# Second message layer: node half of the update in the upper banks, attribute products among the first messages, the second block's turned rows taken earlier

## The diff under test

The node half of W3 goes to banks 4 to 7 in place of 0 to 3, and no longer waits for the first `add_attr`; VectorE takes its four parts alternately with `add_attr(0, s)`. The attribute products of block 1 wait for those parts, since they use the same banks. Eight products of a zero tile follow (`keep_going`). The attribute products of block 2 move from behind the messages of block 0 to between them, as in all later blocks. On VectorE `attr_low(4)` moves ahead of the message inputs of block 0, and `take_turned(1, s)` moves from behind the second mish of block 0 to ahead of it.

```diff
--- before.py
+++ after.py
@@ -1429,7 +1429,7 @@
             def known_part(m):
 
                 dve.wait_ge(mish_g, m + 1)
-                dve.tensor_scalar(known[:, m, :], bank[m][:, 0:NODES], b3c[:, m:m + 1], None, ALU.add).then_inc(m_in, 1)
+                dve.tensor_scalar(known[:, m, :], bank[4 + m][:, 0:NODES], b3c[:, m:m + 1], None, ALU.add).then_inc(m_in, 1)
 
             def mish_out(tile):
 
@@ -1450,11 +1450,10 @@
                 for t in range(NT):
                     table_row(w * NT + t)
                 attr_low(1 + w)
+            dve.wait_ge(rows0_written[0], 32 * NT)
             for s in range(SUB):
+                known_part(s)
                 add_attr(0, s)
-            dve.wait_ge(rows0_written[0], 32 * NT)
-            for m in range(KT):
-                known_part(m)
             for s in range(SUB):
                 mish_out(("z", 0, s))
             attr_low(3)
@@ -1463,10 +1462,12 @@
             for i in range(NB + 1):
                 z_in, z_out, m_now = i + 2 < NB, i + 1 < NB, i < NB
                 for s in range(SUB):
-                    if m_now:
+                    if m_now and i != 1:
                         take_turned(i, s)
                 if z_in:
                     add_attr(i + 2, 0)
+                if i == 0:
+                    attr_low(4)
                 for s in range(SUB):
                     if i >= 1:
                         message_low(i - 1, s)
@@ -1482,8 +1483,9 @@
                         message_onehot(i - 1, s)
                 if m_now:
                     mish_input(("m", i, SUB - 1))
-                if i == 0:
-                    attr_low(4)
+                for s in range(SUB):
+                    if i == 0:
+                        take_turned(1, s)
                 if i + 5 <= NB:
                     attr_low(i + 5)
                 if m_now:
@@ -2144,10 +2146,12 @@
             arrived("w3", 0)
             arrived("w3", 1)
             for m in range(KT):
-                pe.wait_ge(z_sum, ET + m + 1)
-                product(bank[m][:, 0:NODES], lambda k: weight(("w3",), k)[:, m * P:(m + 1) * P], lambda k: xT[:, k, :], KT, mish_g)
+                product(bank[4 + m][:, 0:NODES], lambda k: weight(("w3",), k)[:, m * P:(m + 1) * P], lambda k: xT[:, k, :], KT, mish_g)
             for s in range(SUB):
+                pe.wait_ge(m_in, s + 1)
                 attr_product(1, s)
+            pe.wait_ge(z_sum, ET + 1)
+            keep_going(8, at=0)
             arrived("w2", 0)
             arrived("w2", 1)
             for i in range(NB + 1):
@@ -2155,13 +2159,10 @@
                     if i < NB:
                         turn_hidden(i, s)
                 for s in range(SUB):
-                    if 0 < i and i + 2 < NB:
+                    if i + 2 < NB:
                         attr_product(i + 2, s)
                     if i < NB:
                         message(i, s)
-                for s in range(SUB):
-                    if i == 0:
-                        attr_product(2, s)
                 for s in range(SUB):
                     if i >= 1:
                         aggregate(i - 1, s)
```

## The computation

```python
def mish(x):
    return x * jnp.tanh(jax.nn.softplus(x))

# x: 384 x 512, edge_attr: 6144 x 64
edge_feat = jnp.concatenate([x[src], x[dst], edge_attr], axis=-1)
h = mish(edge_feat @ W1 + b1)              # 6144 x 512
messages = mish(h @ W2 + b2)               # 6144 x 512
agg = jax.ops.segment_sum(messages, dst, num_segments=384)
u = mish(jnp.concatenate([x, agg], axis=-1) @ W3 + b3)
out = u @ W4 + b4
y = x + out                                # then a layer norm with gamma, beta
```

## The kernel as it stood

| | |
|---|---|
| median of three runs | 1713.12 us |
| profiled execution | 1720.29 us, span 1718.4 us |
| TensorE busy over the span | 1502.1 us (87%) |
| VectorE, ScalarE, GpSimd busy | 848.4, 582.7, 414.8 us |
| mean granted TensorE clock | 0.944 |
| the chain that ended last, by engine | PE 58%, DVE 17%, issue 10%, DMA 6%, POOL 5%, ACT 4% |

### One profiled run, no edit

One profiled execution on the slowest core, in us unless ns is written; L12 is line 12 of the kernel. 1 busy time (PEld: TensorE's weight loads), 2 busy tenths in 40 slices (PEclk: granted clock), 3 DMA queues, 4 the chain that ended last, 5 costly groups with the idle time before them and its releaser, 6 DMA issues.

```text
span 1718.4 us, 18366 instructions
## 1 busy us (share of the span) xinstructions
PE 1502.1 (87%) x6053; PEld 909.8 (53%) x6054; DVE 848.4 (49%) x1776; ACT 582.7 (34%) x1260; POOL 414.8 (24%) x354
## 2 busy tenths in 40 slices
PE   6999789969899998869999997588876999898999
PEld 3455445747676665435555554355444654674444
DVE  2487664852212113246776653877485422771442
ACT  1155441601111011257777752444062210431000
POOL 1467773000000000552544200233100000740100
PEclk9999999969999999879999998899977999999999
DMA  9897774314666433753544200223001244640122
GB/s 326 317 339 233 219 239 150 122 31 156 212 224 215 147 126 104 189 125 62 111 96 113 50 0 25 92 74 128 0 0 37 74 171 164 209 117 25 49 75 91
DMA packets 117801, 225.06 MB, mean 131 GB/s; under 512 B 13392, under 2 KB 56016, under 8 KB 116960
## 3 DMA queue, kind: packets, MB, share of 16 engines
q1 hardware_dynamic: 78192, 117.03, 20.1%
q0 software_dynamic: 29952, 88.30, 18.6%
q10 hardware_dynamic: 9584, 18.79, 3.2%
HBM read 205.79 MB, written 18.28 MB: 130 GB/s over the span
## 4 chain that ended last, share of the span: by engine, by line
PE 58%; DVE 17%; issue 10%; DMA 6%; POOL 5%; ACT 4%; SPq 0%; DVEq 0%; ACTq 0%; POOLq 0%
PE bank L1794 19%; PE bank L2048 8%; PE bank L2351 5%; PE bank L2061 4%; PE bank L2308 4%; PE bank L1952 3%; PE bank L1846 2%; POOL edge_rows L634 2%; PE bank L2082 2%; DVE work L1439 1%; DVE stats L1059 1%; PE bank L1894 1%; DMA edge_rows<-edge_destination_rows,dstc 1%; DMA edge_rows<-pair_logits_odd 1%; PE bank L1943 1%
## 5 line engine op out<-in xcount | busy, mean ns | idle before, releaser
L615 POOL TENSOR_TENSOR rstd<-varp,half 128x1 f32<-128x1 f32 x36 | 29.0, 805 | 794.9 <-DVE varp L1061 794.9
L1794 PE MATMUL bank<-wring,hold 128*128 128x512 f32 x384 | 176.8, 608 | 16.9 <-DVE hold L1409 16.9
L1794 PE MATMUL bank<-wring,xT 128*128 128x512 f32 x288 | 128.6, 606 | 7.0 <-DMA wring<-in_L_gnn_Ww 3.6
L1794 PEld LDWEIGHTS bank<-wring,hold 128*128 128x128 f32 x384 | 73.7, 195 | 99.6 <-issue 75.8
L1354 DVE SCALAR_TENSOR_TENSOR big<-bank,b1e,big 128x128 f32<-128x128 f32 (+1 forms) x64 | 24.5, 383 | 154.7 <-ACT big L821 154.7
L767 ACT ACTIVATE leak<-bank 128x512 f32<-128x512 f32 x96 | 52.1, 595 | 142.5 <-PE bank L1943 142.5
L1794 PEld LDWEIGHTS bank<-wring,xT 128*128 128x128 f32 x288 | 55.7, 195 | 76.8 <-issue 72.8
L1952 PE MATMUL bank<-leak,wsel 128*8 128x256 f32 x384 | 94.5, 403 | 0.4 <-DVE logit L1133 0.4
L1767 PE MATMUL bank<-iota,zeros 128*128 128x384 f32 x262 | 88.0, 495 | 0.0
L2351 PE MATMUL bank<-wring,xT 128*128 128x512 f32 x192 | 87.6, 603 | 0.0
L669 POOL DMA_INDIRECT ring<-message_destination_rows,dstc x48 | 80.7, 1680 | 15.7 <-issue 14.3
(11 more groups left out here) (343 smaller groups left out, 3175.8 us busy)
## 6 DMA issues: line engine op xcount, KB each, us to landing
wring<-in_L_ffn_W SPq DMA_DIRECT2D x64, 512.0 KB, 4.8
more<-in_L_ffn_W SPq DMA_DIRECT2D x48, 512.0 KB, 5.8
wring<-in_L_ffn_experts SPq DMA_DIRECT2D x16, 512.0 KB, 4.4
wring<-in_L_gnn_W SPq DMA_DIRECT2D x12, 512.0 KB, 5.4
pair_logits<-leak ACTq DMA_DIRECT2D x3, 1536.0 KB, 12.0
pair_logits_odd<-leak ACTq DMA_DIRECT2D x3, 1536.0 KB, 14.3
big<-pair_logits SPq DMA_DIRECT2D x3, 1536.0 KB, 6.4
edge_rows<-pair_logits_odd SPq DMA_DIRECT2D x3, 1536.0 KB, 9.9
```

Of the source, the lines that this page charges most:

```text
L1794: last = pe.matmul(out, lhs(k), rhs(k), start=(k == 0), stop=(k == n - 1))
```

## Forecast, written ahead of the run

TensorE was taken to bound the message stage from the third block on. Block 1's messages 18.5 us sooner, less some 3 us of waits, plus about 1.7 us of half clock: about 17 us off, 1696.5 us (1690 to 1704).

## Timing with the edit

The edit saved 0.94% of the run time.

The changed kernel takes 1700.47 us (median of 9 runs, 1694.81 to 1706.28), the kernel before 1717.15 us (9 runs). The medians lie 16.7 us apart. The ratio is 0.9906, so 0.9% off, with a 95% interval of 0.9884 to 0.9929. The profiled execution has a span of 1698.5 us against 1718.4 us.

A forecast was written before the change was run, and what follows sets the result against it.

The forecast's parts named there:

- the prediction's sum: Message stage: about 17 us off in all, kept to the end, giving 1696.5 us.
- the new order of the attribute work: Block 2's attribute products go ahead between block 0's messages, freeing the buffer of attributes some 25 us sooner; no separate size.
- both waits: VectorE's 15.64 us before 752.72 and ScalarE's wait for the attribute load ended at 766.35; both were to go.
- The early copy of the second block's turned rows: Taken straight after block 0's message inputs; with the other pieces, block 1's messages begin near 753.5 instead of 772.10, 18.5 us.
- TensorE's waits for VectorE: Third block's mish work is late, so the second and third attribute products wait some 3 us for VectorE.
- the half clock at the start of these messages: At the start of block 1's messages the half clock should go too, about 1.7 us gained.
- The node half in the idle time: Before the first messages: fills TensorE's 7.33 us of idleness; messages start at 732.5 instead of 735.34, 3 us.
- The eight zero products: Ahead of the first messages: about 5 us of work that fits in TensorE's wait.
- The gain was kept to the end: Later blocks: the gain stays, because they are bound by TensorE.
- 24.90 us for a block: From the third block on: TensorE is busy for 24.40 of 24.90 us of a block.

## Afterwards

### Why the prediction's sum was right and one of its steps wrong

**The main cause is the new order of the attribute work.** Before the change, VectorE's next instruction was an addition that needed the third block's attribute product, and TensorE made that product only behind all of the first block's messages. VectorE stood 15.64 us for it, with the mish work of the first two blocks behind it, and the load of the next attributes, which waited for VectorE to free the one buffer, then held ScalarE for 3.19 us more. With this order alone put into the kernel before, the stage of the second layer fell from 350.39 to 337.03 us, 13.4 of the 16.8 us; with the order alone put back into the changed kernel, the stage grew by 11.5 us and the kernel took 1709.6 us, against 1717.16 us for the kernel before. Up to the start of the third block's turning, where the whole change brought 16.1 us, it is 12.1 and 11.9 us, about three quarters. The subtraction that frees the buffer is a part of that: put back alone it cost the stage 3.7 us. The attribute products were not moved by themselves, so their share, some 8 us, is only the difference. The prediction named both waits and was right in them (it had the buffer free 25 us sooner, and it was 22.7 us), but gave this piece no size of its own.

The Trainium skill, "Trainium Kernel Development and Optimization", section Best Practices, advises double-buffering to overlap DMA with compute. No run here has a second attribute buffer; what the traces show is the cost of the one buffer: ScalarE stood 3.47 us for the load when the buffer came free late, and not at all when it came free early.

**The early copy of the second block's turned rows: right in direction, lumped with the rest.** The prediction took the start of the second block's messages from 772.10 to near 753.5 us, 18.5 us sooner. Measured from the last table copy it was 18.8 us sooner. It charged some 3 us for TensorE's waits for VectorE after that; they were 2.52 and 1.39 us, 0.9 us more together. It gave back about 1.7 us for the half clock at the start of these messages; the first tile went from 5.21 to 3.60 us, 1.6 us. By itself the early copy is worth 3.8 to 3.9 us (stage of 337.03 against 333.23 us, and of 337.56 against 333.63 us). It takes no work from VectorE, whose first addition for the fourth block came only 2.1 us sooner; in place of 5.87 us in which TensorE stood it leaves 2.52 and 1.39 us, and the tile behind the wait takes 3.60 us instead of 6.42 us.

**The node half in the idle time: this step was wrong.** The prediction gave it 3 us, "the start of the first messages at 732.5 instead of 735.34". The node half did run without a wait and took 10.49 us instead of 13.23 us. But with the node half put back and the zero products left out, the stage took 333.23 us against 333.63 us: nothing was gained. Counted from the last table copy the first messages were forecast at 27.56 us and began at 29.84 us, against 30.40 us before the change, so 0.6 us sooner and not 3 us. Against the kernel with the node half put back, the mish products began 2.3 us sooner, but the attribute product ahead of the first messages only 1.3 us: it was held up by the last gathered rows, for which VectorE waited 0.92 us. The clock took most of the rest. TensorE began at a granted clock of 0.69, and the first tile took 4.73 us and not 3.67 us; the turning of the second block then started at 46.12 and 46.24 us, 0.1 us apart. In three more traces with the early node half that tile took 5.22 to 5.36 us, and in the other one with the late node half and the new order 3.67 us, so the slow tile is no accident of one trace. The eight zero products, 5.32 us of work, changed nothing that can be measured: without them the stage took 333.85 us.

**The sum held in spite of that, in part by luck.** The forecast was 17 us off and the stage lost 16.76 us, 16.1 us of them by the third block's turning. The 3 us of the node half sat inside the 18.5 us. The first messages began 2.3 us later than forecast (29.84 against 27.56 us from the table copy), but ended only 0.2 us later (46.29 against 46.06 us): with the attribute products among them they took 16.45 us where the forecast allowed 18.5 us (from 732.5 to 751 us). Before the change the half clock lay on them for longer, over the first 6.16 us at 0.54; after it the clock was 0.69 over the first 5.20 us and 1.00 from 736.80 us on. The prediction had no term for that gain.

```profile
735.34:741.50 6.16, 6.16 (x8) 2.68 (x9) 1.74 (x3) 5.77 (x10) 4.94 (x5) 0.54 0.92 212
```

**The gain was kept to the end, as forecast.** From the third block on a block takes 24.00 us with TensorE busy for 23.36 us, and before the change it was 23.50 us in a window of 24.00 us, so nothing there gives the time back. The prediction's 24.90 us for a block was a window somewhat longer than one; its conclusion stands without it. The kernel went from 1717.15 to 1700.47 us, 16.7 us.

### What to carry to other kernels

When an engine works through its instructions in order, look for the one whose operand is made last by another engine, and count all that stands behind it: moving short products in between message tiles of 3.6 us, and one subtraction forward, was worth 12 to 13 us. Filling an idle engine with work that must be done anyway gains only if the next thing it does was waiting for that engine; here it waited in the end for gathered rows, and started at a lower clock. Undo each part of a change by itself: here one part carried about three quarters of the gain, and one carried none.

### What the runs showed of the hardware

The clock at which TensorE takes up work again after a short wait is worth microseconds. All of these are the first message tile (eight matmul instructions) behind a wait, in different kernels; in some an attribute product comes between the wait and the tile:

| idle before | tile |
|---|---|
| under 0.5 us | 3.60 to 3.70 us |
| 2.50 us (first block, zero products left out) | 5.31 us |
| 2.52 us (second block, after the change) | 3.60 us |
| 2.67 us (first block, node half put back) | 3.67 us |
| 3.14 us (first block, fourth subtraction put back) | 5.36 us |
| 3.67 us (first block, after the change) | 4.73 us |
| 4.37 us (first block, early copy put back) | 5.22 us |
| 5.82 us (second block, fourth subtraction put back) | 5.98 us |
| 5.87 us (second block, early copy put back) | 6.42 us |
| 5.87 us (second block, new order alone) | 6.33 us |
| 6.68 us (second block, order put back) | 5.91 us |
| 9.78 us (second block, before the change) | 5.21 us |

The idle time alone doesn't settle it: tiles behind some 2.5 us of it took 3.60 and 5.31 us, and the longest wait is not followed by the slowest tile. With the zero products left out the turning ahead of the wait had itself taken 3.37 us instead of 2.26 us. The window of the slowest tile, with the early copy put back, has a granted clock of 0.57, a mix of the levels 0.5 (1.2 GHz) and 1.0 (2.4 GHz):

```profile
750.50:757.70 7.20, 6.53 (x10) 2.91 (x11) 7.14 (x14) 5.11 (x9) 5.90 (x4) 0.57 0.75 163
```

So in these traces a wait of some 6 us cost up to 2.8 us more than itself. The Trainium skill, "TensorE: Matmul & The Clock Gate", Part 1, says that "the default state is throttled, and activity releases the throttle". The rows agree: 0.57 over the tile behind 5.87 us of idleness, and 1.00 in the blocks where TensorE is busy for 23.36 of 24.00 us.
